# Attention and expert layer on one core: queries of the first batch apart, keys split by block, query rows by way of DRAM

## The chip, the cores and the metric

The kernel runs on one core of a Trainium2 chip. The metric is device time in microseconds (us) of one execution; the median of three executions stands for the kernel. The core has the engines PE (TensorE, matrix products), DVE (VectorE), ACT (ScalarE) and POOL (GpSimd), each of which works through its own list of instructions in order, and SP, which here only issues transfers. DMA transfers are issued from SP, ACT and POOL. "Landing" is the time from a transfer's issue to its completion.

## The reference

x is (4, 256, 128), the context (4, 1601, 128), the mask (4, 1, 256, 1601). There are 16 heads of 8 columns, and a feed-forward layer of 8 experts with 512 hidden columns, of which the two best are mixed for each row.

```python
def _L0_xattn_ref(q, k, v, mask, Wq, bq, Wk, bk, Wv, bv, Wo, bo):
    qh = _split_heads(q @ Wq + bq)
    kh = _split_heads(k @ Wk + bk)
    vh = _split_heads(v @ Wv + bv)
    scores = jnp.einsum('bhqd,bhkd->bhqk', qh, kh) / jnp.sqrt(jnp.float32(D))
    scores = scores + mask * -1000000000.0
    attn = jax.nn.softmax(scores, axis=-1)
    out = jnp.einsum('bhqk,bhkd->bhqd', attn, vh)
    out = out.transpose(0, 2, 1, 3).reshape(q.shape[0], -1, D)
    return out @ Wo + bo

x = x + _L0_xattn_ref(_layernorm(x, axis=-1), ctx_1024, ctx_1024, mask, Wq, bq, Wk, bk, Wv, bv, Wo, bo)
x = x + _L0_ffn_ref(_layernorm(x, axis=-1), Wp, sim_matrix, temperature, W1, b1, W2, b2)
```

## The kernel before, in words

**The loop.** The work is cut into 4 batches of 52 slots. A slot is one group of 4 heads (hg, 4 of them) with one chunk of 128 keys (ch, 13 of them, the last with 65). In a slot PE makes the scores of the 4 heads for all 256 queries (`scores`, L665), DVE adds the transposed mask and writes the sum to SBUF (`add_mask`, L1109), ACT takes the exponential (`exps`, L831), and some slots later PE multiplies with the values (`values`, L716). All four engines follow one written order: "misc" steps (transposes, projections, readings of PSUM) are placed at named slots by the table `during`, and for batch 0 by `first_batch`. The feed-forward work of a batch is done in the slots of the next batch (L737, L747), that of the last batch after the loop.

**Scores in bf16 parts.** Keys and queries are split into three bf16 parts whose sum is the f32 value, and six products of parts are summed in one matrix product of 51 rows: 6 times 8 rows of parts, and 3 rows of ones in `kstack` that meet the 3 parts of a shift in `qstack` (a bound on each row's largest score). So the parts have to be moved across partitions by DMA: `stack_keys(b, hg)` issues 12 transfers from SP (L394), `place_shift(b)` six from SP (L403), and POOL issues 96 for the queries (L518), 4 batches at once, by heads.

**The front.** Before slot 0 the list `before` runs: the biases are transposed, the context of batch 0 is transposed (ctxT, L580) and projected to keys (kT, L584); x of all batches is normalised (DVE L1213 to L1226, with a power on POOL, L473), transposed (xnT0) and projected to queries (q, L574, 2 blocks of 512 columns). DVE splits the queries (L962 to L967) and takes their absolute values (qabs, L968); the keys' largest absolute values (L927) and qabs give the bound `ub` (L936), from which the shift comes. ACT copies the first key part (L865), DVE subtracts it (L917), ACT copies the second (L868), DVE makes the third (L920), each over all 1601 columns. All four blocks of values (v, L591 and L976) and three mask blocks (maskT, L600 and L817) follow. POOL fills the rows of ones in `kstack` by two memsets over 3 partitions (L461), and PE's first step waits for these (`consts`, L564).

**SP's list** in order: context of batch 0, Wk, biases, masks 0 to 2 of batch 0, `stack_keys(0, 0)`, `place_shift(0)`, masks 3 to 6, context of batch 1, `stack_keys(0, 1)` to `(0, 3)`, W1, W2. Then for batch 1: masks 0 to 2, `stack_keys(1, 0)`, context of batch 2, `place_shift(1)`, masks 3 to 6, `stack_keys(1, 1)` to `(1, 3)`, and so on for the other batches. `stack_keys(b, 0)` waits for `ksplit_done`, which POOL raises at the end of `split_keys(b)`. PE has the mask steps of batch 1 at slots 42, 44, 46, 48 and 50 of batch 0; the step at slot 48 needs mask 3 of batch 1.

**POOL's list** in order: constants, the power for the first normalisation, the 96 query transfers, the output bias added to xs (L526), a wait for `sq_pool` (raised by DVE's `norm_sim`, which comes at slot 12) and the power that follows (L529), then for each batch `split_keys` (L480 to L492, waits at L482 for `ub` of that batch, slot 26), `split_shift` (L503 to L506) and three small powers.

```python
                            pool.dma_start(qstack[row:row + times * (HD - 1) + 1:times, :, pair],
                                           qpart[qp][head * HD:(head + 1) * HD, :].rearrange("d (b s) -> d b s", b=B)
                                           ).then_inc(qs_in[hg], 16)
```

Of the kernel before, what the change touches and what calls it, by code (L numbers as in the profile page):

```python
# [17 lines left out]
ALU = mybir.AluOpType  # L18
# [35 lines left out]
def layer(nc, x, ctx_kv, mask, Wq, bq, Wk, bk, Wv, bv, Wo, bo, Wp, sim, temp, W1, b1, W2, b2, out):  # L54
# [10 lines left out]
    QDMAS = 4 * len(TERMS)  # L65
# [5 lines left out]
    NT = B * TT  # L71
    FC = F // P
# [9 lines left out]
    before = [("bias", 0, 0)] + [("ctxT", 0, i) for i in range(NK4)] + [("kT", 0, i) for i in range(NK4)] + \  # L82
        [("xnT0", 0, i) for i in range(NT // 4)] + [("q", 0, i) for i in range(B * S // BANK)] + \
        [("shift", 0, 0)] + [("v", 0, i) for i in range(NK4)] + [("maskT", 0, i) for i in range(MB)]
# [4 lines left out]
                   (26, "simT", 0, 0), (28, "WpT", 0, 0), (30, "WpSim", 0, 0)]  # L89
# [10 lines left out]
    def by_act(step):  # L100
        return step[0] in SCALAR_KINDS
# [52 lines left out]
    taken_at = {g + 1: n // NCH for g, tiles in values_in.items() for n in tiles if n % NCH == NCH - 1}  # L154

    with ExitStack() as ctx:
# [99 lines left out]
        def attempt(ctx, exact):  # L256
# [30 lines left out]
            x_in, w_in, ctx_in, w1_in, w2_in = (sem(n) for n in ("x_in", "w_in", "ctx_in", "w1_in", "w2_in"))  # L287
            mask_in = [sem(f"mask_in{i}") for i in range(MB)]
            k_in, q_in = sem("k_in"), sem("q_in")
            kcopy_done, krest_done, qsplit_done = sem("kcopy_done"), sem("krest_done"), sem("qsplit_done")  # L290
            ks_in = [sem(f"ks_in{i}") for i in range(HG)]
            qs_in = [sem(f"qs_in{i}") for i in range(HG)]
# [65 lines left out]
            def _(sp):  # L358
                def load_ctx(b):
                    full = (NCH - 1) * P  # L360
                    if b > 0:

                        sp.wait_ge(misc_full, number["ctxT", b - 1, NK4 - 1] + 1)
                    sp.dma_start(ctx_nat[:, 0:NCH - 1, :],
                                 ctx_kv[b, 0:full, :].rearrange("(c p) d -> p c d", p=P)).then_inc(ctx_in, 16)
                    sp.dma_start(ctx_nat[0:KEYS[-1], NCH - 1, :], ctx_kv[b, full:KV, :]).then_inc(ctx_in, 16)
# [12 lines left out]
                def stack_keys(b, hg):  # L379
# [38 lines left out]
                for b in range(B):  # L418
                    if b == 0:
                        sp.dma_start(w1[:, :, :], W1.rearrange("e d f -> d e f")).then_inc(w1_in, 16)  # L420
                        for hg in range(HG):
                            sp.wait_ge(qs_in[hg], 16 * QDMAS)

                        sp.wait_ge(qabs_done, 1)
# [21 lines left out]
            def _(pool):  # L446
                chain = [0]

                def link(ins):
# [3 lines left out]

                link(nc.gpsimd.memset(ident[:, :], 0.0))
                nc.gpsimd.affine_select(out=ident[:, :], in_=ident[:, :], compare_op=ALU.not_equal, fill=1.0, base=0,
                                        pattern=[[-1, P]], channel_multiplier=1).then_inc(consts, 1)
                link(nc.gpsimd.memset(minus_half[:, :], -0.5))
                link(nc.gpsimd.memset(euler[:, :], math.e))

                for a in range(2):  # L460
# [12 lines left out]
                nc.gpsimd.tensor_tensor(rstd[:, :], var_eps[:, :], minus_half[:, :], ALU.pow).then_inc(rstd_ready, 1)  # L473
# [25 lines left out]
                def split_shift(b):  # L499
                    pool.wait_ge(dve_took, by_vector[number["shift", b, 0]])  # L500

                    pool.wait_ge(shift_in, 16 * 2 * PARTS * b)
# [7 lines left out]
                for hg in range(HG):  # L510
                    for qp, kp in sorted((qp, kp) for kp, qp in TERMS):

                        pool.wait_ge(qsplit_done, qp + 1)
# [804 lines left out]
```

## Time and profile before

| what | us |
|---|---|
| runs | 476.05, 474.96, 470.97 |
| median | 474.96 |
| profiled execution, whole | 476.83 |
| its span, first to last instruction | 475.2 |
| DVE starts on slot 0 | 52.24 |
| PE busy | 393.8 (83% of the span) |
| DVE busy | 368.1 (77%) |
| ACT busy | 309.4 (65%) |
| POOL busy | 122.9 (26%) |

The span is 1.6 us shorter than the execution around it. Busy shares are means over the front, 208 slots and a tail, which have different limits; a wait is read at its place in the span. In a row of a timeline the columns are start, duration of the whole piece, engine, line, operation, the tile written and the tiles read, shapes, count of instructions, and in square brackets the idle time before it with what ended it.

### The profile page before, as it was taken

Reading aid. Unit: us, or ns where it says so; the run is one execution under the profiler, and the core shown is the slowest. Engines: PE = TensorE matmul, PEld = TensorE weight load, DVE = VectorE, ACT = ScalarE, POOL = GpSimd, SP = SyncE. Lnnn points to the kernel's source line nnn. Section 1 sums busy time; section 2 is a strip of 40 time slices with the busy share of each in tenths; the row PEclk is TensorE's granted clock in tenths of the full one; section 3 lists DMA queues with packets and bytes.
Section 4 is the critical chain, followed back from the end, with each engine's and each line's share of the span. In section 5 each row is a group of like instructions: output and inputs, shape, how many; then the busy total and the mean of one; then the engine's idle time right before and its main releaser. Section 6 shows DMA issues by size and latency. Waiting matters only on the chain.

```text
span 475.2 us, 9551 instructions
## 1 busy us (share of the span) xinstructions
PE 393.8 (83%) x3686; PEld 223.3 (47%) x3686; DVE 368.1 (77%) x590; ACT 309.4 (65%) x382; POOL 122.9 (26%) x221
## 2 busy tenths in 40 slices
PE   0815698678888989999998979999979799988893
PEld 0504233223343545554663536654745455366783
DVE  3395599889799598988977888889988998946332
ACT  1302497669577588578975795778957885964250
POOL 9269999480000016500000129000000000001000
PEclk9977589789899898999998979999999999999897
DMA  7023754924534000233332000223410000000000
GB/s 220 0 42 59 199 102 88 359 79 111 119 65 110 0 1 2 46 103 85 66 63 73 1 1 4 52 68 65 80 31 2 1 1 1 2 1 12 0 1 15
DMA packets 27693, 27.75 MB, mean 58 GB/s; under 512 B 6022, under 2 KB 21756, under 8 KB 27644
## 3 DMA queue, kind: packets, MB, share of 16 engines
q1 hardware_dynamic: 22492, 24.58, 21.3%
q0 software_dynamic: 3072, 1.59, 1.8%
q10 hardware_dynamic: 2080, 0.93, 0.8%
q8 instruction: 30, 0.49, 0.4%
q14 instruction: 19, 0.16, 0.1%
HBM read 15.04 MB, written 0.52 MB: 33 GB/s over the span
## 4 chain that ended last, share of the span: by engine, by line
PE 64%; DVE 19%; issue 7%; ACT 3%; POOL 2%; SPq 2%; DMA 1%; DVEq 0%; POOLq 0%; ACTq 0%
PE pv L716 17%; PE ffn L747 13%; PE ffn L737 10%; PE score L665 10%; DVE tiles L1109 9%; PE misc L600 3%; PE misc L584 3%; POOL kstack L461 2%; PE misc L591 2%; DVE kmax L927 1%; DVE hid L1178 1%; DMA mask_nat<-in_mask_Bx1xSxS_ff_dram 1%; SPq L394 1%; SPq L403 1%; PE score L584 1%
## 5 line engine op out<-in xcount | busy, mean ns | idle before, releaser
L1109 DVE TENSOR_TENSOR tiles<-score,maskT 128x1024 f32<-128x1024 f32 (+1 forms) x208 | 248.5, 1218 | 29.6 <-PE score L665 17.9
L831 ACT ACTIVATE tiles<-tiles 128x1024 f32<-128x1024 f32 (+1 forms) x208 | 210.1, 1052 | 26.4 <-DVE tiles L1109 24.7
L716 PE MATMUL pv<-tiles,vals 128*9 128x256 f32 (+1 forms) x1664 | 116.8, 402 | 0.1
L665 PE MATMUL score<-qstack,kstack 51*128 51x256 bf16 (+1 forms) x832 | 85.2, 289 | 10.0 <-DVE tiles L1109 9.7
L747 PE MATMUL ffn<-w,hid 128*128 128x128 f32 x512 | 68.3, 286 | 2.1 <-DVE xs L1195 1.3
L737 PE MATMUL ffn<-xn2T,w 128*128 128x256 f32 x256 | 67.7, 401 | 1.6 <-DVE hid L1178 1.5
L747 PEld LDWEIGHTS ffn<-w,hid 128*128 128x128 f32 x512 | 62.7, 197 | 8.8 <-issue 5.6
L665 PEld LDWEIGHTS score<-qstack,kstack 51*128 51x128 bf16 (+1 forms) x832 | 25.6, 97 | 75.9 <-issue 39.4
L716 PEld LDWEIGHTS pv<-tiles,vals 128*9 128x9 f32 (+1 forms) x1664 | 36.4, 92 | 49.0 <-issue 24.7
L535 POOL TENSOR_TENSOR rstd<-var_eps,minus_half 128x2 f32<-128x2 f32 x4 | 2.8, 707 | 210.3 <-DVE var_eps L1029 210.3
L518 POOL DMA_DIRECT2D qstack<-hid x96 | 52.4, 556 | 12.5 <-DVE hid L962 12.5
L737 PEld LDWEIGHTS ffn<-xn2T,w 128*128 128x128 f32 x256 | 45.9, 194 | 15.0 <-issue 6.3
L840 ACT ACTIVATE hid<-ffn,bias_cols 128x256 f32<-128x256 f32 x48 | 20.2, 471 | 37.6 <-PE ffn L737 36.5
L1195 DVE SCALAR_TENSOR_TENSOR xs<-ffn,comb,xs 128x128 f32<-128x128 f32 x64 | 22.3, 348 | 23.6 <-PE ffn L747 22.5
L851 ACT ACTIVATE hid<-hid 128x1024 f32<-128x1024 f32 x32 | 31.8, 1048 | 3.4 <-DVE hid L1178 2.8
L1178 DVE TENSOR_TENSOR hid<-ffn,bias_cols 128x512 f32<-128x512 f32 x40 | 26.9, 687 | 8.6 <-PE ffn L737 8.1
L600 PE MATMUL misc<-ident,mask_nat 128*128 128x128 f32 (+1 forms) x92 | 17.2, 312 | 12.3 <-DMA mask_nat<-in_mask_Bx1xSxS_ff_dram 9.8
L817 ACT ACTIVATE maskT<-misc 128x512 f32<-128x512 f32 (+1 forms) x25 | 14.0, 559 | 19.0 <-PE misc L600 19.0
L485 POOL TENSOR_TENSOR kT<-kT,kpart 128x128 f32<-128x128 f32 (+1 forms) x39 | 14.9, 421 | 23.0 <-DVE ub L936 23.0
L600 PEld LDWEIGHTS misc<-ident,mask_nat 128*128 128x128 f32 (+1 forms) x92 | 11.3, 155 | 18.2 <-issue 12.4
L809 ACT ACTIVATE kT<-misc,bias_cols 128x512 f32<-128x512 f32 (+1 forms) x13 | 7.8, 601 | 17.8 <-PE misc L584 17.8
L584 PE MATMUL misc<-ctxT,wk 128*128 128x512 f32 (+1 forms) x26 | 14.8, 655 | 0.6 <-DVE onat L1015 0.4
(162 smaller groups left out, 278.0 us busy)
## 6 DMA issues: line engine op xcount, KB each, us to landing
mask_nat<-in_mask_Bx1xSxS_ff_dram SPq DMA_DIRECT2D x24, 256.0 KB, 3.1
kstack<-kpart SPq DMA_DIRECT2D x64, 75.0 KB
kstack<-kpart SPq DMA_DIRECT2D x64, 50.0 KB
ctx_nat<-in_ctx_dram SPq DMA_DIRECT2D x4, 768.0 KB
w<-in_L_ffn_W_dram SPq DMA_DIRECT2D x1, 2048.0 KB, 8.6
kstack<-kpart SPq DMA_DIRECT2D x64, 25.0 KB
qstack<-hid POOLq DMA_DIRECT2D x96, 16.0 KB, 2.3
xs<-in_x_dram ACTq DMA_DIRECT2D x1, 512.0 KB, 7.1
```

The source lines that it names most:

```text
L518: pool.dma_start(qstack[row:row + times * (HD - 1) + 1:times, :, pair], qpart[qp][head * HD:(head + 1) * HD, :].rearrange("d (b s) -> d b ...
L584: last = nc.tensor.matmul(misc[:, 0:k1 - k0], wk[:, :], ctxT[:, k0:k1], start=True, stop=True)
L600: last = nc.tensor.transpose(misc[0:k, at:at + P], mask_nat[:, n4 % MB, t, j * P:j * P + k], ident[:, :])
L665: last = nc.tensor.matmul(to[0:k, a * BANK + j * S:a * BANK + (j + 1) * S], kstack[rt, pair, ch * P:ch * P + k], qstack[rt, b, pair], star ...
L716: last = nc.tensor.matmul(pv[32 * j:32 * j + HD + 1, 0:S], vals[0:k, ch, 4 * hg + j, :], tiles[0:k, g % NB, at:at + S], start=(ch == 0), s ...
L737: last = nc.tensor.matmul(bank[:, j * S:(j + 1) * S], w1[:, h * HALF + e, c * P:(c + 1) * P], xn2T[:, :], start=True, stop=True)
L747: last = nc.tensor.matmul(bank[:, 0:D], hid[:, e * FC + c, part * P:(part + 1) * P], w2[:, (h * HALF + e) * FC + c, :], start=(c == 0), st ...
L831: nc.scalar.activation(tiles[0:k, g % NB, :], tiles[0:k, g % NB, :], ACT.Exp).then_inc(exp_done, 1)
L851: nc.scalar.activation(layer_e, layer_e, ACT.Gelu).then_inc(gelu_done, 1)
L1109: return nc.vector.tensor_tensor(tiles[0:k, buffer, :].rearrange("p (h s) -> p h s", h=4), scores[0:k, :].rearrange("p (h s) -> p h s", h= ...
L1178: nc.vector.tensor_tensor(hid[:, e * FC + 2 * part:e * FC + 2 * part + 2, :], ffn[(b * UNITS + place[unit]) % 2][:, :].rearrange("p (c s) ...
L1195: nc.vector.scalar_tensor_tensor(out=xs[:, n2, :], in0=ffn[n % 2][:, 0:D], scalar=comb[:, t, g_e:g_e + 1], in1=xs[:, n2, :], op0=ALU.mult, ...
```

## The change

- In the front only batch 0's queries are normalised, transposed, projected and split (2 row tiles in place of 8). x comes in two transfers. The other 6 row tiles are normalised on DVE ahead of the first value block, and transposed and projected in slots 5, 9, 11 and 13 of batch 0, read by ACT; DVE splits them in slots 15 to 18, 768 columns at a time.
- Query parts are written to a scratch tensor in DRAM (3 transfers for batch 0, later 3 for batches 1 to 3) and read back into `qstack` by rows, 2 transfers for each of 6 terms and each batch: 12 for batch 0 in the front, 36 for the others. All are issued by POOL. The 36 stand behind POOL's wait for `sq_pool`, and ahead of `split_keys(1)`. `norm_sim`, which raises `sq_pool`, goes from slot 12 to slot 24.
- Batch 0's keys are split block by block, as each block of 512 columns stands in PSUM: ACT writes the first part from PSUM, DVE the rest from PSUM, ACT the second part, DVE the third.
- The context comes in four transfers with a semaphore each; a block is projected when its own transpose has been read.
- The rows of ones are a memset of 3 rows of 1601 bf16 and two transfers; PE's first step waits for the identity matrix alone.
- `place_shift` has 3 transfers in place of 6. Value blocks 1 to 3 of batch 0 go into slots 3, 6 and 8.

```diff
-    QDMAS = 4 * len(TERMS)
...
+    QTILES = [(0, TT), (TT, 3 * TT), (3 * TT, NT)]
+    REST_SLOT = 15
...
-                   (26, "simT", 0, 0), (28, "WpT", 0, 0), (30, "WpSim", 0, 0)]
+                   (5, "xnT0", 0, 1), (9, "xnT0", 0, 2), (11, "q", 0, 1), (13, "q", 0, 2),
+                   (29, "simT", 0, 0), (31, "WpT", 0, 0), (33, "WpSim", 0, 0)]
...
     def by_act(step):
+        if step[1] == 0 and step[0] in ("kT", "xnT0", "q"):
+            return step[0] != "kT" and step[2] > 0
...
+    q_dram = nc.dram_tensor("q_scratch", [PARTS, P, B * S], BF16, kind="Internal").ap()
...
+                    for i in range(NK4 - 1):
...
+                        sp.dma_start(ctx_nat[:, c0:c1, :],
+                                     ctx_kv[b, c0 * P:c1 * P, :].rearrange("(c p) d -> p c d", p=P)
+                                     ).then_inc(ctx_in[i], 16)
+                    sp.dma_start(ctx_nat[0:KEYS[-1], NCH - 1, :], ctx_kv[b, full:KV, :]).then_inc(ctx_in[NK4 - 1], 16)
...
-                            sp.wait_ge(*((kcopy_done, kp + 1) if kp < PARTS - 1 else (ksplit_done, 1)))
+                            sp.wait_ge(*((k0_done, NK4), (k1_done, NK4), (ksplit_done, 1))[kp])
...
-                        for a in range(2):
-                            row = RT * a + i
-                            sp.dma_start(qstack[row:row + 1, b], shift_part[i][a:H:2, :]).then_inc(shift_in, 16)
+                        sp.dma_start(qstack[i:i + RT + 1:RT, b], shift_part[i][:, :]).then_inc(shift_in, 16)
...
-                        sp.wait_ge(qabs_done, 1)
+                        sp.wait_ge(qabs_done, 2)
...
+                ones = tiles[0:PARTS, BUFFERS - 1, :].bitcast(BF16)[:, 0:KV]
...
+                for a in range(2):
+                    pool.dma_start(kstack[RT * a:RT * a + PARTS, :, :], each_row(ones, PAIRS)).then_inc(ones_in, 16)
                 link(nc.gpsimd.memset(euler[:, :], math.e))
...
-                    nc.gpsimd.memset(kstack_flat[RT * a:RT * a + PARTS, :].bitcast(U32),
-                                     0x3F803F80).then_inc(consts, 1)
-                pool.wait_ge(consts, 3)
                 link(nc.gpsimd.memset(blk[:, :], 1.0))
...
+                def send_queries(b0, b1, first):
+                    for qp in range(PARTS):
+                        pool.wait_ge(qsplit_done, first + qp + 1)
+                        pool.dma_start(q_dram[qp, :, b0 * S:b1 * S],
+                                       qpart[qp][:, b0 * S:b1 * S]).then_inc(q_out[first + qp], 16)
+                    for b in range(b0, b1):
+                        for qp, kp in sorted((qp, kp) for kp, qp in TERMS):
+                            pool.wait_ge(q_out[first + qp], 16)
+                            times = PARTS - kp
+                            for a in range(2):
+                                row = RT * a + ROW0[kp] + qp
+                                heads = q_dram[qp, a * HD:(a + 1) * HD, b * S:(b + 1) * S]
+                                heads = bass.AP(heads.tensor, heads.offset,
+                                                [list(heads.ap[0]), [2 * HD * B * S, PAIRS], list(heads.ap[1])])
+                                pool.dma_start(qstack[row:row + times * (HD - 1) + 1:times, b], heads
+                                               ).then_inc(qs_in[b], 16)
...
+                send_queries(0, 1, 0)
+                pool.wait_ge(ve_ready, 2)
+                nc.gpsimd.tensor_tensor(rstd[:, TT:NT], var_eps[:, TT:NT], minus_half[:, TT:NT],
+                                        ALU.pow).then_inc(rstd_ready, 1)
...
                 pool.wait_ge(sq_pool, 1)
                 nc.gpsimd.tensor_tensor(tiny[0:E, 3:4], tiny[0:E, 2:3], minus_half[0:E, 0:1],
                                         ALU.pow).then_inc(rsim_ready, 1)
+                send_queries(1, B, PARTS)
...
-                        pe.wait_ge(ctx_in, 32 * (b + 1))
+                        pe.wait_ge(ident_ready, 1)
+                        pe.wait_ge(ctx_in[i], 16 * (b + 1))
...
-                        pe.wait_ge(act_took, by_scalar[number["ctxT", b, NK4 - 1]])
+                        if b == 0:
+                            pe.wait_ge(k_in, 16 * 4)
+                        pe.wait_ge(act_took, by_scalar[number["ctxT", b, i]])
...
                 def stacked(b, hg):
                     pe.wait_ge(ks_in[hg], 16 * KDMAS * (b + 1))
-                    if b == 0:
-                        pe.wait_ge(qs_in[hg], 16 * QDMAS)
                     if hg == 0:
-                        pe.wait_ge(shift_in, 16 * 2 * PARTS * (b + 1))
+                        pe.wait_ge(ones_in, 16 * 2)
+                        pe.wait_ge(qs_in[b], 16 * QDMAS)
+                        pe.wait_ge(shift_in, 16 * PARTS * (b + 1))
...
+                def second_part(i):
+                    act.wait_ge(krest_done, i + 1)
+                    k0, k1 = i * BANK, min((i + 1) * BANK, KV)
+                    nc.scalar.activation(kpart[1][:, k0:k1], kT[:, k0:k1], ACT.Copy).then_inc(k1_done, 1)
...
+                        if b == 0:
+                            if i == 0:
+                                act.wait_ge(dve_took, by_vector[number["bias", 0, 0]])
+                            act.wait_ge(misc_full, n + 1)
+                            nc.scalar.activation(kpart[0][:, k0:k1], misc[:, 0:k1 - k0], ACT.Identity,
+                                                 bias=bias_cols[:, EF + 1:EF + 2]).then_inc(k0_done, 1)
+                            if i > 0:
+                                second_part(i - 1)
+                            if i == NK4 - 1:
+                                second_part(i)
+                            return
...
+                def first_keys(i, bank):
+                    k0, k1 = i * BANK, min((i + 1) * BANK, KV)
+                    dve.wait_ge(k0_done, i + 1)
+                    nc.vector.scalar_tensor_tensor(out=kT[:, k0:k1], in0=bank[:, 0:k1 - k0],
+                                                   scalar=bias_cols[:, EF + 1:EF + 2], in1=kpart[0][:, k0:k1],
+                                                   op0=ALU.add, op1=ALU.subtract).then_inc(krest_done, 1)
+                    dve.wait_ge(krest_done, i + 1)
+                    dve.sem_inc(dve_took, 1)
+                    link(nc.vector.tensor_reduce(kmax4[:, i:i + 1], kpart[0][:, k0:k1], AX_X, ALU.max,
+                                                 apply_absolute_value=True))
+                    if i == NK4 - 1:
+                        nc.vector.tensor_reduce(kmax[:, :], kmax4[:, 0:NK4], AX_X, ALU.max).then_inc(kstat_done, 1)
+                        bound(0)
+                    for j in [i - 1] * (i > 0) + [i] * (i == NK4 - 1):
+                        dve.wait_ge(k1_done, j + 1)
+                        k0, k1 = j * BANK, min((j + 1) * BANK, KV)
+                        link(nc.vector.tensor_tensor(kpart[2][:, k0:k1], kT[:, k0:k1], kpart[1][:, k0:k1], ALU.subtract))
+                    if i == NK4 - 1:
+                        dve.sem_inc(ksplit_done, 1)
...
+                def norm_first(n0, n1, nth):
...
+                    chain[0] += n1 - n0
+                    dve.wait_ge(dve_step, chain[0])
+                    nc.vector.tensor_scalar(var_eps[:, n0:n1], moments[:, n0:n1, 1], LN_EPS, None,
+                                            ALU.add).then_inc(ve_ready, 1)
...
+                def scale_first(n0, n1, nth):
+                    dve.wait_ge(rstd_ready, nth)
+                    for n in range(n0, n1):
+                        nc.vector.tensor_scalar(xn1[:, n * D:(n + 1) * D], xs[:, n, :], moments[:, n, 0:1],
+                                                rstd[:, n:n + 1], ALU.subtract, ALU.mult).then_inc(xn1_ready, 1)
...
+                    if kind == "kT" and i == 0:
+                        scale_first(0, TT, 1)
                     if kind == "v" and i == 0:
+                        dve.wait_ge(x_in, 16)
+                        norm_first(TT, NT, 2)
+                        scale_first(TT, NT, 2)
                         dve.wait_ge(w_in, 16 * 8)
-                    if n > 0:
...
                         add_mask(g)
-                        if b == 0 and slot == 12:
+                        if b == 0 and slot == 24:
                             norm_sim()
-                        if b == 0 and slot == 25:
+                        if b == 0 and REST_SLOT <= slot <= REST_SLOT + PARTS:
+                            if slot == REST_SLOT:
+                                dve.wait_ge(act_took, by_scalar[number["q", 0, len(QTILES) - 1]])
+                            split_queries(1, B, PARTS, slot - REST_SLOT)
+                        if b == 0 and slot == 27:
```

On POOL, from the first normalisation's power to the end of the first `split_keys`, the kernel before has these rows (hid is the memory that holds the query parts; q_scratch is the tensor in DRAM):

```order
L473 TENSOR_TENSOR rstd<-var_eps,minus_half 128x8
L518 DMA qstack<-hid 8x4x256 x96
L526 TENSOR_TENSOR xs<-xs,bo_all 128x1024
L529 TENSOR_TENSOR tiny<-tiny,minus_half 8x1
L480 CAST kpart<-kT 128x1601
L485 TENSOR_TENSOR kT<-kT,kpart 128x128 x12
```

and the changed kernel these:

```order
L482 TENSOR_TENSOR rstd<-var_eps,minus_half 128x2
L489 DMA q_scratch<-hid 128x256 x3
L500 DMA qstack<-q_scratch 8x8x256 x12
L540 TENSOR_TENSOR rstd<-var_eps,minus_half 128x6
L546 TENSOR_TENSOR xs<-xs,bo_all 128x1024
L549 TENSOR_TENSOR tiny<-tiny,minus_half 8x1
L489 DMA q_scratch<-hid 128x768 x3
L500 DMA qstack<-q_scratch 8x8x256 x36
L508 CAST kpart<-kT 128x1601
L513 TENSOR_TENSOR kT<-kT,kpart 128x128 x12
```

The 96 transfers ahead of the power on tiny have become 3 and 12 ahead of it, and 3 and 36 between it and the first key cast.

On DVE, slots 13 to 24 of batch 0, the kernel before has these rows after its slot 12 (tiles is the masked score of a slot, tiny the scratch of `norm_sim`):

```order
L1093 RECIPROCAL tiny<-tiny 128x1
L1094 TENSOR_TENSOR junk<-sim_rows 8x128
L1095 TENSOR_REDUCE tiny<-junk 8x1
L1096 TENSOR_SCALAR tiny<-tiny 8x1
L1109 TENSOR_TENSOR tiles<-score,maskT 128x1024 x6
L1169 COPY osum<-pv 128x256
L1109 TENSOR_TENSOR tiles<-score,maskT 128x1024
```

and the changed kernel these after its slot 12 (w is the memory of W2, which holds the f32 queries, hid that of their parts):

```order
L1174 TENSOR_TENSOR tiles<-score,maskT 128x1024 x3
L982 CAST hid<-w 128x768
L1174 TENSOR_TENSOR tiles<-score,maskT 128x1024
L985 TENSOR_TENSOR hid<-w,hid 128x768
L986 CAST hid<-hid 128x768
L1174 TENSOR_TENSOR tiles<-score,maskT 128x1024
L989 TENSOR_TENSOR hid<-hid 128x768
L1174 TENSOR_TENSOR tiles<-score,maskT 128x1024
L992 SCALAR_TENSOR_TENSOR qabs<-w 128x768
```

The four instructions of `norm_sim` are gone from here (they follow slot 24), and five over 768 columns stand between the masked scores of slots 15 to 18.

## Rows read from the trace of the kernel before

**Rows 1.** Page, the chain that ended last, share of the span by engine.

```profile
PE 64%; DVE 19%; issue 7%; ACT 3%; POOL 2%; SPq 2%; DMA 1%; DVEq 0%; POOLq 0%; ACTq 0%
```

**Rows 2.** Chain in order of time: start us, us, what.

```profile
7.28 5.44 POOL kstack L461
...
47.49 2.90 DMA mask_nat<-in_mask_Bx1xSxS_ff_dram
...
117.42 2.81 DMA mask_nat<-in_mask_Bx1xSxS_ff_dram
```

**Rows 3.** Timeline of SP, 0 to 75 us.

```profile
24.78 18.56 SPq L394 DMA_DIRECT2D kstack<-kpart  x12
43.39 4.05 SPq L403 DMA_DIRECT2D qstack<-shift_part  x6
47.49 4.52 SPq L375 DMA_DIRECT2D mask_nat<-in_mask_Bx1xSxS_ff_dram  x4
```

**Rows 4.** Timeline of PE, 0 to 75 us.

```profile
12.86 0.29 PE L565 MATMUL misc<-ident,bias_rows 34*128 34x34 f32 x1 [12.86 <-POOL kstack L461]
...
16.79 3.75 PE L584 MATMUL score<-ctxT,wk 128*128 128x512 f32 x4 [0.78 <-ACT ctxT L800]
...
37.53 2.08 PE L591 MATMUL misc<-wv,ctxT 128*128 128x128 f32 x8
```

**Rows 5.** Timeline of DVE, 0 to 60 us.

```profile
7.96 1.65 DVE L1213 BATCH_NORM_STATS2 stats<-xs 128x6 f32<-128x128 f32 x8 [6.00 <-DMA xs<-in_x_dram]
...
15.26 2.14 DVE L1226 TENSOR_SCALAR hid<-xs,moments,rstd 128x128 f32<-128x128 f32 x8 [1.63 <-POOL rstd L473]
...
26.69 0.69 DVE L962 CAST hid<-w 128x1024 bf16<-128x1024 f32 x1
27.41 1.23 DVE L964 TENSOR_TENSOR hid<-w,hid 128x1024 f32<-128x1024 f32 x1
...
41.39 0.67 DVE L976 TENSOR_TENSOR vals<-misc,bv_all 128x512 f32<-128x512 f32 x1
...
52.24 1.23 DVE L1109 TENSOR_TENSOR tiles<-score,maskT 128x1024 f32<-128x1024 f32 x1 [8.79 <-issue]
```

**Rows 6.** Windows: stretch, its length, busy us of each engine (count), granted clock, DMA.

```profile
50.00:60.00 10.00, 7.86 (x46) 3.65 (x50) 6.66 (x6) 5.95 (x9) 10.00 (x20) 0.50 0.78 209
60.00:70.00 10.00, 9.86 (x112) 3.71 (x109) 9.57 (x13) 9.03 (x11) 10.00 (x20) 0.83 0.53 97
```

**Rows 7.** The query transfers' line, L518: durations, then landing.

```profile
L518 POOL DMA_DIRECT2D qstack<-hid x96: 547/547/1046, 27.7 to 79.6; - x96
...
DMA to landing us min/median/max: 1.8/2.3/6.2
```

**Rows 8.** Timeline of DVE, 50 to 130 us.

```profile
86.30 2.35 DVE L1109 TENSOR_TENSOR tiles<-score,maskT 128x1024 f32<-128x1024 f32 x2
...
121.35 1.23 DVE L1109 TENSOR_TENSOR tiles<-score,maskT 128x1024 f32<-128x1024 f32 x1 [1.08 <-PE score L665]
```

**Rows 9.** Timeline of POOL, 75 to 165 us.

```profile
83.98 1.52 POOL L480 CAST kpart<-kT 128x1601 bf16<-128x1601 f32 x1 [0.91 <-ACT kT L809]
91.49 4.95 POOL L485 TENSOR_TENSOR kT<-kT,kpart 128x128 f32<-128x128 f32 x13 [5.99 <-DVE ub L936]
...
98.11 4.96 POOL L492 TENSOR_TENSOR kpart<-kT,kpart 128x128 bf16<-128x128 f32 x13
```

**Rows 10.** Timeline of SP, 50 to 165 us.

```profile
103.15 8.88 SPq L394 DMA_DIRECT2D kstack<-kpart  x12
112.07 0.44 SPq L364 DMA_DIRECT2D ctx_nat<-in_ctx_dram  x1
112.55 0.71 SPq L366 DMA_DIRECT2D ctx_nat<-in_ctx_dram  x1
113.30 4.07 SPq L403 DMA_DIRECT2D qstack<-shift_part  x6
117.42 3.97 SPq L375 DMA_DIRECT2D mask_nat<-in_mask_Bx1xSxS_ff_dram  x4
```

More of the change, by code:

```diff
@@ L507, in split_shift @@
                                             ALU.subtract).then_inc(shift_ready, 1)
[L510 to L520 removed]
+                send_queries(0, 1, 0)
+                pool.wait_ge(ve_ready, 2)
+                nc.gpsimd.tensor_tensor(rstd[:, TT:NT], var_eps[:, TT:NT], minus_half[:, TT:NT],
+                                        ALU.pow).then_inc(rstd_ready, 1)
                 bov = bass.AP(bo_all[:, :].tensor, bo_all[:, :].offset,
@@ L861, in _ @@
                     misc_step(n, kind, b, i)
-                    if kind == "kT" and i == NK4 - 1:
-                        act.wait_ge(act_took, by_scalar[n])
-                        nc.scalar.activation(kpart[0][:, :], kT[:, :], ACT.Copy).then_inc(kcopy_done, 1)
-                    if kind == "shift":
-                        act.wait_ge(krest_done, 1)
-                        nc.scalar.activation(kpart[1][:, :], kT[:, :], ACT.Copy).then_inc(kcopy_done, 1)
                 for b in range(B):
@@ new lines, in split_queries @@
+                def split_queries(b0, b1, first, part):
+                    cols = slice(b0 * S, b1 * S)
+                    if part == 0:
+                        nc.vector.tensor_copy(qpart[0][:, cols], qs[:, cols]).then_inc(qsplit_done, 1)
+                    elif part == 1:
+                        dve.wait_ge(qsplit_done, first + 1)
+                        link(nc.vector.tensor_tensor(qrest[:, cols], qs[:, cols], qpart[0][:, cols], ALU.subtract))
+                        nc.vector.tensor_copy(qpart[1][:, cols], qrest[:, cols]).then_inc(qsplit_done, 1)
+                    elif part == 2:
+                        dve.wait_ge(qsplit_done, first + 2)
+                        nc.vector.tensor_tensor(qpart[2][:, cols], qrest[:, cols], qpart[1][:, cols],
+                                                ALU.subtract).then_inc(qsplit_done, 1)
+                    else:
+                        nc.vector.scalar_tensor_tensor(out=qabs[:, cols], in0=qs[:, cols], scalar=-1.0, in1=qs[:, cols],
+                                                       op0=ALU.mult, op1=ALU.max).then_inc(qabs_done, 1)
@@ L970, in misc_step @@
+                        dve.wait_ge(dve_took, by_vector[number["bias", 0, 0]])
+                        nc.vector.tensor_scalar(qs[:, 0:S], misc[:, 0:S], INV_SQRT_D, bias_cols[:, EF:EF + 1],
+                                                ALU.mult, ALU.add).then_inc(dve_took, 1)
+                        dve.wait_ge(dve_took, by_vector[n])
+                        for part in range(PARTS + 1):
+                            split_queries(0, 1, 0, part)
                     elif kind == "v":
@@ L1228, in _ @@
                 for n, (kind, b, i) in enumerate(before):
-                    if kind == "shift":
-                        for part in range(NK4):
-                            key_extremes(0, part)
-                        split_keys_first()
+                    if kind == "kT" and i == 0:
+                        scale_first(0, TT, 1)
                     if kind == "v" and i == 0:
+                        dve.wait_ge(x_in, 16)
+                        norm_first(TT, NT, 2)
+                        scale_first(TT, NT, 2)
```

142 lines of the change are left out of this document (61 added, 81 removed).

## The prediction

> **What bounds the kernel now.** I read the chain that ended last first. By engine it is PE 64% and DVE 19% [rows 1]: most of it is the loop, where PE and DVE take turns, so what one of the two saves there is worth something and what POOL or SP saves is not. In order of time the same chain shows two places where something else holds everything up [rows 2]. In the front it runs through POOL's memsets of the rows of ones, the second of which ends at 12.7, and later through a mask transfer issued at 47.49. And in the loop it goes once more through a mask transfer, issued at 117.42.
>
> SP's timeline explains the first place [rows 3]. The 12 key transfers begin at 24.78 and take 18.56, the six shift transfers 4.05 more, and only then, at 47.49, can the mask transfer go that slot 0 needs. DVE starts on slot 0 at 52.24 [rows 5], 4.75 after that issue. So the front lasts 52 us and SP's list sets its end. The 12 transfers don't need 18.56: the same 12 of batch 1 take 8.88 when nothing is waited for [rows 10]. The rest is waiting for key parts, and these are late because PE does nothing until 12.86, released by the memsets [rows 4].
>
> SP's later timeline explains the second place [rows 10]. The mask transfer of 117.42 stands behind the shift transfers (113.30), two context transfers, and the 12 key transfers of 103.15. Those wait for POOL's key split: its last part runs from 98.11 for 4.96 [rows 9]. The masked score of slot 48 follows at 121.35 [rows 8]. So there is no slack here: what POOL finishes later, slot 48 begins later. This is the place on which the forecast rests.
>
> **The front, part by part.** The memsets go. PE can then start when the context lands; x, 512 KB, had landed at 7.96 [rows 5]. The first key product also needs Wk and the biases, issued behind the context; I put it at 9.8 in place of 16.79 [rows 4], with 8 as the early bound. From that product to the first key transfer it was 8.0 us; now two query steps stand between the four products, and I take 10, so 19.8. With the split by blocks the second and third parts should be ready while the first four transfers go out, and the 12 take about 9.1: 28.9. (If they are not ready, up to 18.56 - 8.88 = 9.7 comes back.) Three shift transfers at 4.05/6 = 0.68 make 2.0: 30.9. With the same 4.75 to the first masked score, slot 0 starts at 35.6, which is 16.6 earlier.
>
> Beside this runs the new route of the queries. Their parts are ready at about 19.5; a write and its landing, some 2.5, lead to 22; 12 reads at 0.65 (below) to 29.8. Behind these on POOL stands the second normalisation's power, and for that DVE waits, with six scalings and a value block queued behind it; 4 us for all of this leads to 33.8. SP's list covers it by 2 us. At 1.09 a read and 2.2 a write it would be 43, and slot 0 would start there.
>
> **The loop of batch 0.** What left the front comes back in the slots. DVE gets five split instructions at three quarters of the width seen, 2 at 0.69 and 3 at about 1.23 [rows 5]: 0.75 x 5.07 = 3.8; and three value blocks, two of 0.67 and a short one: 1.6. PE gets those value blocks (a block at 2.08/2 to 2.08 [rows 4], so 2.3 to 4.5), 1.5 query products at 1.9 (3.75 for two [rows 4]) and six transposes, some 7 to 9 in all, in slots 3 to 13. Before, PE and DVE were busy for 9.86 and 9.57 of the 10 us from 60 [rows 6], so this isn't free. It lies between 5.4 (DVE's alone) and 14 (all in a row); I take 8 up to slot 24. `norm_sim` only moves within this stretch.
>
> **POOL's list, the decisive term.** Before, slot 24 was masked 35.2 after slot 0 began (86.30 + 2.35/2 - 52.24 [rows 8, 5]). Now `norm_sim` is ready at 35.6 + 35.2 + 8 = 78.8. Only then POOL passes its wait; a power, the first write and its landing take 4: 82.8. Then come the 36 reads, with `split_keys(1)` queued behind them, SP's key transfers behind that, and masks and PE behind SP.
>
> What is a read's issue worth? The transfers of before took POOL 547 ns each, nearly without exception [rows 7], with 32 rows of 512 bytes each. The new ones have 64 rows. Bounds: 0.547, if the price is by transfer, and 1.09, if it is by row. (Below 0.547 nothing in the trace speaks for it.) SP spends 0.44 on a context transfer of 1536 rows and 0.68 on a shift transfer of 8 [rows 10, 3], so there the issue is not by row. I take 0.65, near the row seen: 36 x 0.65 = 23.4, to 106.2.
>
> The Trainium skill, "DMA: Bandwidth & Descriptors", in its section on the anatomy of one DMA by the gpsimd path, says that generating descriptors is a small, variable part, and that many can be emitted before a further cost shows. By that the reads would cost 0.55, and the sum would be 3.7 lower. No row of this trace shows two sizes from POOL.
>
> The key split then takes 1.5 for the cast that was hidden before, as it ran ahead of the 5.99 of waiting for `ub`, and 11.6 as before (91.49 to 103.07) [rows 9]: with gaps 13.2, to 119.4. SP then needs 8.88 for keys, four context transfers in place of two (0.44 to 0.71 each, 2.1 in all) and 2.0 for three shift transfers: 132.4, where the mask transfer of slot 48 is issued. The masked score of slot 48 came 121.35 - 117.42 = 3.9 later: 136.3. Before it was at 121.35. So slot 48 is 15.0 late, although slot 0 is 16.6 early. PE stands still for some 15 us ahead of it. After the quiet stretch in the front the granted clock was 0.50 for ten us [rows 6], that is, its lower level of 1.2 GHz; I add 2 for such a restart. From there all is as before, since later batches send no queries in the loop.
>
> Sum: +17 on the profiled execution's 476.83, 493.8. That execution lies 1.9 above the median of 474.96; on the median it is 492.
>
> **Bounds of the sum.** Lowest: slot 0 at 33.5, 5.4 in the slots, reads at 0.547, 3 ahead of them, no restart: 33.5 + 35.2 + 5.4 + 3 + 19.7 + 13.1 + 13.0 + 3.9 = 126.8, which is +5, 480. Highest: slot 0 at 43, 11 in the slots, 8.6 ahead of the reads (three writes at 2.2), 39.4 for the reads: 43 + 35.2 + 11 + 8.6 + 39.4 + 13.2 + 13.0 + 3.9 = 167.3, which is +46 and with the restart 523.
>
> **Rivals.** (1) The front's gain stays. If POOL's reads are through before they matter, slot 48 comes when slots 24 to 47 let it: 16.6 gained, 8 given back in the slots, 466. The price decides: slot 48 is in time if the reads give up 15 of their 23.4, so below 0.23 us each. The row at 547 ns speaks against it; for it, only that the order of POOL's list may be passed in less time than I count. Chance 0.07. (2) The price goes by rows: 1.09 a read. Then queries hold up slot 0 as well, and the time is around 519. Chance 0.13. (3) The front isn't shortened as far: the key parts come late, since DVE has the query split between the blocks, and the 12 transfers stretch over their old 18.56; slot 0 starts at 45, and as the stall follows all the same, 501. Chance 0.10. (4) Everything lies at the low bounds and the loss stays within what can be told: around 478. Chance 0.06. The forecast has 0.64.
>
> **How the numbers follow.** A measurement of this kernel tells about 1%, 4.7 us, from no change. Faster by more: rival 1, 0.07. Within: rival 4, 0.06. Slower: the forecast and rivals 2 and 3, 0.87. The range runs from the low bound, 480, into rival 2 as far as 513; below it lie rivals 1 and 4, above it most of rival 2's far end.
>
> **What would show it.** In the changed profile: slot 0's masked score at about 36; POOL's first read behind `norm_sim` at about 83 and the 36 reads at 0.65 each; the first key cast of batch 1 right behind them, at about 106, with no wait for `ub`; SP's key transfers of batch 1 from about 119; then PE's mask step of slot 48 waiting for a mask transfer for some 15 us, with DVE, ACT and PE idle together. The forecast is wrong if that mask step does not wait, or if the reads take under 0.3 or over 0.9 each; the front's part is wrong if slot 0 starts later than 40.

## The result, and the profile after

The changed kernel takes 495.53 us (median of 10 runs, 491.88 to 498.79), the kernel before 476.13 beside it: a ratio of 1.0416, with a 95% interval of 1.037 to 1.0462. Medians are over all runs of a kernel, ratios leave out the runs in a slower state at a lower clock, so a ratio can differ a little from the quotient of two medians. The prediction was 492.0, and slower. The profiled execution of the changed kernel has a span of 497.2.

DVE's timeline of the changed kernel, the masked scores of slots 0 and 24, `norm_sim`'s last instruction, and the masked scores of slots 47 and 48 (start, duration, engine, line, operation, tiles, shapes, count, idle before):

```profile
39.77 1.22 DVE L1174 TENSOR_TENSOR tiles<-score,maskT 128x1024 f32<-128x1024 f32 x1 [1.94 <-issue]
...
83.38 1.22 DVE L1174 TENSOR_TENSOR tiles<-score,maskT 128x1024 f32<-128x1024 f32 x1
...
85.33 0.14 DVE L1161 TENSOR_SCALAR tiny<-tiny 8x1 f32<-8x1 f32 x1
...
114.13 1.22 DVE L1174 TENSOR_TENSOR tiles<-score,maskT 128x1024 f32<-128x1024 f32 x1
139.52 1.22 DVE L1174 TENSOR_TENSOR tiles<-score,maskT 128x1024 f32<-128x1024 f32 x1 [24.18 <-PE score L693]
```

Against [rows 5, 8]: slot 0 starts 12.5 earlier (39.77, before 52.24), slot 48 18.2 later (139.52, before 121.35). Just ahead of slot 48 DVE stands idle for 24.18 in one piece. Until slot 47 the change is a gain: 114.13, where the kernel before was at 119.06. POOL's and SP's timelines say what slot 48 waited for:

```profile
85.56 0.55 POOL L549 TENSOR_TENSOR tiny<-tiny,minus_half 8x1 f32<-8x1 f32 x1 [45.89 <-DVE tiny L1161]
86.07 1.73 POOL L489 DMA_DIRECT2D q_scratch<-hid  x3
88.61 19.96 POOL L500 DMA_DIRECT2D qstack<-q_scratch  x36 [0.81 <-DMA q_scratch<-hid]
108.56 1.54 POOL L508 CAST kpart<-kT 128x1601 bf16<-128x1601 f32 x1
110.19 4.95 POOL L513 TENSOR_TENSOR kT<-kT,kpart 128x128 f32<-128x128 f32 x13
...
116.80 4.91 POOL L520 TENSOR_TENSOR kpart<-kT,kpart 128x128 bf16<-128x128 f32 x13
```

```profile
22.76 10.38 SPq L408 DMA_DIRECT2D kstack<-kpart  x12
33.19 1.66 SPq L415 DMA_DIRECT2D qstack<-shift_part  x3
34.90 4.63 SPq L389 DMA_DIRECT2D mask_nat<-in_mask_Bx1xSxS_ff_dram  x4
...
121.79 8.89 SPq L408 DMA_DIRECT2D kstack<-kpart  x12
130.72 1.54 SPq L377 DMA_DIRECT2D ctx_nat<-in_ctx_dram  x3
...
134.54 4.79 SPq L389 DMA_DIRECT2D mask_nat<-in_mask_Bx1xSxS_ff_dram  x4
```

POOL idles 45.89, until `norm_sim` lets it pass. Then writes, 36 reads, and right behind them the first key cast of batch 1, without the wait for `ub` that stood there before [rows 9]: the bound had long been ready. SP's 12 key transfers begin when the key split ends, and the mask transfer comes out at 134.54 (before 117.42 [rows 10]). PE's row closes the chain; its idle time is the same stretch:

```profile
137.85 1.09 PE L628 MATMUL misc<-ident,mask_nat 128*128 128x128 f32 x4 [24.67 <-DMA mask_nat<-in_mask_Bx1xSxS_ff_dram]
```

This is the second place of [rows 2], where the same step waited 2.25 before:

```profile
120.36 0.63 PE L600 MATMUL misc<-ident,mask_nat 128*128 128x128 f32 x4 [2.25 <-DMA mask_nat<-in_mask_Bx1xSxS_ff_dram]
```

The engines' sums don't show it: DVE's busy time is 366.8 (before 368.1), PE's 401.1 (before 393.8). The work is nearly the same, and most of the loss is a wait.

### The profile page after: what moved, and what is told of

Its sections match the earlier page's. It is cut to its first block, busy times and chain, and to the rows that moved or that the text cites. A ratio compares the mean times of both kernels' runs of the same rounds, so it can differ in the third digit from the quotient of the medians.

```text
span 497.2 us, 9541 instructions
## 1 busy us (share of the span) xinstructions
PE 401.1 (81%) x3688; PEld 226.6 (46%) x3688; DVE 366.8 (74%) x601; ACT 310.7 (62%) x388; POOL 92.8 (19%) x181
## 4 chain that ended last, share of the span: by engine, by line
PE 58%; DVE 15%; POOL 7%; issue 6%; SPq 2%; ACT 2%; DMA 1%; DVEq 0%; ACTq 0%; POOLq 0%
PE pv L744 14%; PE ffn L775 13%; PE ffn L765 10%; PE score L693 9%; DVE tiles L1174 7%; POOL qstack L500 4%; PE misc L628 3%; PE misc L619 3%; PE misc L612 2%; SPq L408 2%; DVE hid L1243 1%; POOL kT L513 1%; POOL kpart L520 1%; DVE kmax L999 1%; PE misc L606 1%
## 5 line engine op out<-in xcount | busy, mean ns | idle before, releaser
L765 PEld LDWEIGHTS ffn<-xn2T,w 128*128 128x128 f32 x256 | 45.7, 194 | 15.1 <-issue 6.5
L1260 DVE SCALAR_TENSOR_TENSOR xs<-ffn,comb,xs 128x128 f32<-128x128 f32 x64 | 22.3, 348 | 24.4 <-PE ffn L775 23.4
L500 POOL DMA_DIRECT2D qstack<-q_scratch x48 | 26.7, 565 | 3.0 <-DMA q_scratch<-hid 3.0
L619 PE MATMUL misc<-wv,ctxT 128*128 128x128 f32 (+1 forms) x104 | 17.8, 318 | 0.5 <-DVE vals L1041 0.2
L513 POOL TENSOR_TENSOR kT<-kT,kpart 128x128 f32<-128x128 f32 (+1 forms) x39 | 14.8, 415 | 17.1 <-DVE ub L1008 17.0
```

The costliest lines, as they stand in the source:

```text
L619: last = nc.tensor.matmul(misc[0:k, j * P:(j + 1) * P], ctxT[:, c * P:c * P + k], wv[:, :], start=True, stop=True)
L765: last = nc.tensor.matmul(bank[:, j * S:(j + 1) * S], w1[:, h * HALF + e, c * P:(c + 1) * P], xn2T[:, :], start=True, stop=True)
L1260: nc.vector.scalar_tensor_tensor(out=xs[:, n2, :], in0=ffn[n % 2][:, 0:D], scalar=comb[:, t, g_e:g_e + 1], in1=xs[:, n2, :], op0=ALU.mult, ...
```

## The experiments

All are edits of the changed kernel, unless another is named. Times stand beside runs of the kernel before on the same chip.

**e1: `norm_sim` back at slot 12.**

```diff
-                        if b == 0 and slot == 24:
+                        if b == 0 and slot == 12:
                             norm_sim()
```

> norm_sim back at slot 12, all else as in the changed kernel. Theory (POOL's list decides): POOL no longer waits for slot 24 but only for the query split of slots 15 to 18, so its first write goes at about 67, the 36 reads end at about 92 instead of 108.5, slot 48 comes at about 123.5 instead of 139.5, and the time is about 16 lower, 479 to 480. Rival (the loss is the work that was put into the slots and the traffic by DRAM, wherever it is queued): slot 48 as late as before, 495.

Measured 478.78 beside 476.24: ratio 1.0075 (1.003 to 1.012). POOL's timeline of e1:

```profile
70.36 0.54 POOL L489 DMA_DIRECT2D q_scratch<-hid  x1 [1.43 <-DVE hid L989]
70.89 3.40 POOL L500 DMA_DIRECT2D qstack<-q_scratch  x6
75.19 16.57 POOL L500 DMA_DIRECT2D qstack<-q_scratch  x30 [0.90 <-DMA q_scratch<-hid]
91.76 1.54 POOL L508 CAST kpart<-kT 128x1601 bf16<-128x1601 f32 x1
```

The writes now wait for DVE's split alone, and the cast starts at 91.76 in place of 108.56, 16.8 earlier. PE's mask step of slot 48 follows:

```profile
120.79 1.09 PE L628 MATMUL misc<-ident,mask_nat 128*128 128x128 f32 x4 [7.21 <-DMA mask_nat<-in_mask_Bx1xSxS_ff_dram]
```

It starts 17.1 earlier, with a wait of 7.21 in place of 24.67, and the median falls by 16.8. All of the difference comes back in the time, so nothing else held slot 48 until then. The rival (the work in the slots is the loss) is out as the cause of most of it: that work is all still there.

**e2: only batch 1's reads ahead of the key split.**

```diff
+                    read_queries(b0, min(b1, b0 + 1), first)
+
+                def read_queries(b0, b1, first):
+
                     for b in range(b0, b1):
...
                         split_shift(b + 1)
+                        if b == 0:
+                            read_queries(2, B, PARTS)
```

> norm_sim at slot 24 as in the changed kernel; ahead of the key split POOL issues only the 12 reads of batch 1, the 24 of batches 2 and 3 follow the shift split. Theory: 24 x 0.555 = 13.3 leave the chain, the first key cast starts at about 95, slot 48 at about 126, time about 482. Rival (work and traffic): 495.

Measured 483.59: 1.0157 (1.0081 to 1.0233). POOL's timeline of e2:

```profile
88.85 6.71 POOL L504 DMA_DIRECT2D qstack<-q_scratch  x12 [0.81 <-DMA q_scratch<-hid]
95.56 1.54 POOL L512 CAST kpart<-kT 128x1601 bf16<-128x1601 f32 x1
...
111.27 13.28 POOL L504 DMA_DIRECT2D qstack<-q_scratch  x24
```

The first key cast starts 13.0 earlier. PE's mask step of slot 48:

```profile
126.10 1.08 PE L634 MATMUL misc<-ident,mask_nat 128*128 128x128 f32 x4 [12.46 <-DMA mask_nat<-in_mask_Bx1xSxS_ff_dram]
```

That is 11.8 earlier. The 24 reads take 13.28 where they stand now and cost little there, but not nothing: from the issue of the mask of slot 48 (121.71) to this step it is 4.39, in the changed kernel 3.31 and in e1 3.00, where no reads were issued just before. In e3 it is 4.61. That the reads beside it are the reason is likely and was not tested.

**e3: both edits.**

> Both edits. Theory: the reads of batch 1 end at about 77, before the keys of batch 1 are even there, so the key split waits for the bound of slot 26 again as before, is done at about 100, and slot 48 comes at about 118 (its own pace would be 115.4); 21 to 22 lower than the changed kernel, about 474, that is 2 below the kernel before. Rival (the gain of the front is given back by the work in the slots): 480 or more.

Measured 472.45: 0.9922 (0.9887 to 0.9957), faster than the kernel before. POOL's and PE's timelines of e3:

```profile
80.76 1.52 POOL L512 CAST kpart<-kT 128x1601 bf16<-128x1601 f32 x1 [1.39 <-ACT kT L857]
87.51 4.95 POOL L517 TENSOR_TENSOR kT<-kT,kpart 128x128 f32<-128x128 f32 x13 [5.23 <-DVE ub L1014]
```

```profile
116.87 1.09 PE L634 MATMUL misc<-ident,mask_nat 128*128 128x128 f32 x4 [3.00 <-DMA mask_nat<-in_mask_Bx1xSxS_ff_dram]
```

The wait for `ub` is back (5.23, before 5.99 [rows 9]): the queries no longer stand in the key split's way. So something of the front's gain is real, and the place of the reads in POOL's list had turned it into a loss. What is left is small: slot 0 is masked 13.6 earlier than before (38.64 for 52.24), slot 24 only 3.0 (83.28 for 86.30). Most of the gain goes between these two slots, where the moved work now stands.

**e4: the rows of ones later.** Their two transfers wait until batch 0's rows are normalised.

```diff
-                for a in range(2):
-                    pool.dma_start(kstack[RT * a:RT * a + PARTS, :, :], each_row(ones, PAIRS)).then_inc(ones_in, 16)
...
+                pool.wait_ge(xn1_ready, TT)
+                for a in range(2):
+                    pool.dma_start(kstack[RT * a:RT * a + PARTS, :, :], each_row(ones, PAIRS)).then_inc(ones_in, 16)
                 send_queries(0, 1, 0)
```

> The two transfers of the rows of ones go out only when batch 0's rows are normalised (about 13), all else as in the changed kernel. Theory A (these transfers, 24 runs each on few DMA engines, clog the engines and hold up the issue on ACT and SP): ACT's issue of wp falls from 4.7 to under 1, the table load from 12.1 to 7 or 8, the first key product from 14.1 to 12, slot 0 from 39.8 to about 37.5, time 2 lower. Theory B (more transfers in flight, as context and x go in pieces): the 4.7 stays, the time stays at 495.

ACT's timeline, of the changed kernel and then of e4:

```profile
4.97 4.71 ACTq L910 DMA_DIRECT2D wp<-in_L_ffn_Wp_dram  x1
9.71 1.48 ACTq L910 DMA_DIRECT2D wo<-in_L_xattn_Wo_dram  x1
11.22 0.83 ACTq L910 DMA_DIRECT2D tiny<-n_L_ffn_temperature_dram  x1
12.08 1.28 ACT L834 ACT_TABLE_LOAD   x1 [12.08 <-issue]
```

```profile
4.96 0.38 ACTq L911 DMA_DIRECT2D wp<-in_L_ffn_Wp_dram  x1
5.38 0.45 ACTq L911 DMA_DIRECT2D wo<-in_L_xattn_Wo_dram  x1
5.86 0.94 ACTq L911 DMA_DIRECT2D tiny<-n_L_ffn_temperature_dram  x1
6.83 1.28 ACT L835 ACT_TABLE_LOAD   x1 [6.83 <-issue]
```

Theory A holds, and for more than expected. With the ones late, ACT no longer stands still in the issue of wp, its table load starts 5.3 earlier, the first key product starts at 9.45 in place of 14.12, and DVE masks slot 0 at 34.78 in place of 39.77 (38.69 in e10, a second profile of the changed kernel). SP's three first masks are issued in 1.41 in place of 6.68. The time came to 493.46, a ratio of 1.0383 (1.0289 to 1.0478): that can't be told from the changed kernel by times alone; PE's mask step of slot 48 came at 133.64, 4.2 earlier. The other profiles bear it out: the issue of wp takes 3.1 to 4.7 in all seven with the ones early, and 0.38 in e7 and 0.37 in e8, which have them late.

**e5: the second normalisation out of the front** (sums after slot 0, scaling after slot 3).

```diff
                     if kind == "v" and i == 0:
-                        dve.wait_ge(x_in, 16)
-                        norm_first(TT, NT, 2)
-                        scale_first(TT, NT, 2)
                         dve.wait_ge(w_in, 16 * 8)
...
                         add_mask(g)
+                        if b == 0 and slot == 0:
+                            dve.wait_ge(x_in, 16)
+                            norm_first(TT, NT, 2)
+                        if b == 0 and slot == 3:
+                            scale_first(TT, NT, 2)
```

> The changed kernel, but the normalisation of the other six row tiles goes out of the front: its sums follow slot 0 on DVE, its scaling slot 3. So slot 0 no longer waits for POOL's front reads and the power behind them. Theory (two ends meet: the first value block is ready at 37.83, the mask transfer of slot 0 lands at 37.7): slot 0 stays at 39.8 within 0.3, time 495. Rival (the queries' way alone sets slot 0): DVE's 2.4 of waiting and the 1.6 of scaling leave the front, slot 0 at 36 to 37.5.

Measured once, it took 497.67. PE's mask step of slot 0, in the changed kernel and then in e5:

```profile
38.04 1.09 PE L628 MATMUL misc<-ident,mask_nat 128*128 128x128 f32 x4 [5.07 <-DVE vals L1041]
```

```profile
37.09 1.09 PE L628 MATMUL misc<-ident,mask_nat 128*128 128x128 f32 x4 [4.94 <-DMA mask_nat<-in_mask_Bx1xSxS_ff_dram]
```

The releaser changes from DVE's value block to the mask transfer, and the step hardly moves: 0.95, more than the 0.3 I had set, but no more than the front moves by itself. e5 masks slot 0 at 38.82; the changed kernel does so at 39.77 in one profile and at 38.69 in another (e10), and with the same front e1 and e3 at 38.39 and 38.64. Two waits ended together there, and taking this one away brings nothing. Taking away the other alone was not tried.

**e6: e3 with the mask of slot 48 ahead of the context and shift transfers in SP's list.**

```diff
+                        load_mask(b + 1, MB, MB + 1)
                         if b + 2 < B:
                             load_ctx(b + 2)
                         place_shift(b + 1)
-                        load_mask(b + 1, MB, NM2)
+                        load_mask(b + 1, MB + 1, NM2)
```

> e3 (both edits), and in SP's list mask 3 of the next batch goes ahead of the context and the shift transfers of that batch. Theory (the mask of slot 48 stands behind 3.7 of other issues): the 3.0 that slot 48 still waits in e3 falls to under 0.5, time 3 lower than e3, about 469.5. Rival (the wait only moves to the shift of slot 52, or SP is held by the mask's own wait for slot 42): 472 as e3.

A miss: 473.18, ratio 0.9966 (0.9938 to 0.9995), no better than e3. PE's mask steps of slots 48 and 50 in e6:

```profile
113.68 0.66 PE L635 MATMUL misc<-ident,mask_nat 128*128 128x128 f32 x4 [1.09 <-DVE onat L1087]
...
117.71 0.63 PE L635 MATMUL misc<-ident,mask_nat 128*128 128x128 f32 x4 [1.73 <-DMA mask_nat<-in_mask_Bx1xSxS_ff_dram]
```

At slot 48 the wait for the mask is gone, as the theory had it; what is left there is a wait for DVE. A new wait of 1.73 stands at slot 50, whose mask is still behind the context and shift transfers. Counting the masked scores on DVE, slot 48 is 3.8 ahead of e3, slot 50 3.0, slot 104 2.3 and slot 182 0.6. So the gain at slot 48 is given back, a part at slot 50 and most in later batches; by what there wasn't settled.

**e7 and e8: e6 with e4's edit, and that with e5's edit.**

> e6 and the transfers of ones late (the edit of e4). Theory: slot 0 is 4 to 5 earlier as in e4, at about 34, and nothing later gives it back, as slot 48 has no wait left: about 465. Rival (the gain is given back at slot 48 or by the keys of batch 1): 468 or more.

> e7 and the late normalisation (the edit of e5). Theory (two ends meet): slot 0 within 0.3 of e7, the work moved into the slots costs 0 to 2: 465 to 467. Rival (POOL's front reads set slot 0): 1.5 to 3 below e7.

e7 takes 469.32, 0.9889 (0.984 to 0.9938), e8 469.97, 0.9893 (0.9835 to 0.995), beside 475.08. e7 is 3.9 below e6, about what slot 0 gained (34.66 for 38.69); that it doesn't reach 465 is e6's miss once more. e8 has slot 0 at 35.30, 0.6 later than e7 where 0.3 was allowed, and is no faster, as for e5. e7 and e8 can't be told apart by times; both are about 1% below the kernel before, and the fastest versions here.

**e9: the kernel before with `norm_sim` at slot 24 alone; e10: the changed kernel again.**

> The kernel before with one part of the change alone: norm_sim at slot 24. Theory (the place of norm_sim costs only through the transfers queued behind it): POOL passes its wait at about 88.5 instead of 82.5, the first key cast of batch 1 is done by 91, just as the bound of slot 26 comes, the key split ends at about 103 as before: 475, no difference. Rival (norm_sim at slot 24 itself delays the key split of batch 1): slot 48 and the time 4 to 6 later.

> The changed kernel once more, on the chip of this call, for a second profile: 493 to 497; POOL's reads at 0.555 to 0.561 each, slot 48 at 138 to 140, and the granted clock of the last batch's slots again below 1.00 if that belongs to the kernel, at 1.00 if it belongs to the one execution.

e9: 476.58 beside 476.56, 1.0005 (0.9968 to 1.0042). Its POOL timeline:

```profile
88.22 0.57 POOL L529 TENSOR_TENSOR tiny<-tiny,minus_half 8x1 f32<-8x1 f32 x1 [6.37 <-DVE tiny L1096]
88.75 1.51 POOL L480 CAST kpart<-kT 128x1601 bf16<-128x1601 f32 x1
92.94 4.93 POOL L485 TENSOR_TENSOR kT<-kT,kpart 128x128 f32<-128x128 f32 x13 [2.68 <-DVE ub L936]
```

POOL waits 6.37 longer for `norm_sim`, and of the 5.99 of waiting for `ub` [rows 9] 2.68 are left: the later place was covered as long as nothing else stood behind it. (The bound itself came 1.4 later in this profile, and slot 48 with it, at 122.77; the time shows nothing of that.) So there the late wait costs nothing by itself. In the changed kernel both parts cost: against e3 the 24 reads without the late wait cost 6.3 (e1), the late wait with only batch 1's 12 reads behind it 11.1 (e2), and both together 23.1.

e10: 494.13, 1.0345 (1.0275 to 1.0416), with reads at 561 ns in the middle, slot 48 at 138.96 and PE's wait there at 24.27. The granted clock was again below 1.00 in the last batch; what follows from that is said below.

## Why the prediction was right

The way was right at every step: queries ahead of keys on POOL, keys ahead of masks on SP, the mask of slot 48 in front of PE. The terms, each against its measurement:

| term | predicted | measured |
|---|---|---|
| first key product | 9.8 | 14.12 |
| from it to the first key transfer | 10 | 8.64 |
| 12 key transfers of the front | 9.1 | 10.38 |
| slot 0 masked | 35.6 | 39.77 |
| from there to `norm_sim` done | 43.2 | 45.7 |
| from there to the first read | 4 | 3.1 |
| 36 reads | 23.4 | 19.96 |
| key split | 13.2 | 13.2 |
| SP, keys to the mask's issue | 13.0 | 12.75 |
| from there to slot 48 masked | 3.9 | 4.98 |
| slot 48 masked | 136.3 | 139.52 |

The sum came out 3.2 early at slot 48. The front (4.2), the slots (2.5) and the last step (1.1) were put too low, the reads (3.4), the step before them (0.9) and SP's part (0.3) too high. So the way was right by reasoning, and that the number came so near is in part luck.

**The front** is the term that was off most, by 4.2; slot 0 at 39.77 only just kept the bound of 40 that I had set for it. I put the first key product at 9.8 by the landing of x and let nothing stand in ACT's way. It was ACT that was late: its transfers stuck in the issue until 12, so its first reading of PSUM came at 13.4. e4 shows the cause, and with it gone the product starts at 9.45. There too it comes right behind ACT's readings (they end at 9.21) and not behind a landing, so the nearness to my 9.8 is luck. The cover of 2 us that I gave the queries' way by SP's list was in fact none: writes took 2.3 to 3.9 to land, and value block and mask met at 37.8. e5 shows that the value block's part is worth nothing by itself.

**The slots** took 10.5 in place of 8, and 11.4 in e10. That is within the bounds of 5.4 and 14, but the sum of the highest bound used 11 for this term, not 14, and so was too narrow there. The stretch from slot 0 to slot 24 took back most of what the front had gained: 9.6 of 12.5.

**The reads** went by the transfer. Line L500 of the changed kernel (count, durations least, middle and most, then landing):

```profile
L500 POOL DMA_DIRECT2D qstack<-q_scratch x48: 561/561/615, 27.5 to 108.0; - x48
...
DMA to landing us min/median/max: 2.0/2.1/2.7
```

64 rows cost 561 ns, 32 rows 547 [rows 7], and the writes of 128 rows 564 in the middle. So the low bound was nearly the price, and rival 2 (by row) is out. The Trainium skill's "DMA: Bandwidth & Descriptors", in its section on the anatomy of one DMA by the gpsimd path, says that many descriptors can be emitted before a further cost shows. The trace agrees: twice the rows took 14 ns more.

**The stall** was called some 15 and is 24.67. Only its end had been worked out; its start had not. By itself slot 48 would have come at about 115, since slot 24 was masked at 83.4, 2.9 earlier than before. The 15 was slot 48's lateness against the kernel before, which is what the time shows.

**The restart** was priced at 2. The clock did fall: with PE idle from 113.2 on, the windows row of the changed kernel for the stall (columns as in [rows 6]) has the granted clock at 0.50, the lower of its two levels (1.2 GHz).

```profile
118.00:138.00 20.00, 0.15 (x1) 0.18 (x2) 0.00 (x0) 0.00 (x0) 5.80 (x14) 0.50 0.43 106
```

Its price was smaller than 2. From the mask's issue to slot 48 it took 1.1 more than before, of which 0.7 is in the transposes (1.09, before 0.63) and the scores (0.61, before 0.39). Slots 48 to 52 took 7.7, before 7.6; but that doesn't show that a low clock costs nothing, as the granted clock was low there before, too (0.57 from 121 to 125).

The rest of the profiled difference, 22.0 in span against 18.2 at slot 48, arises in the last batch. There the granted clock was between 0.69 and 0.97 in four windows of 10 us from 368 on, and 1.00 from 340 to 440 in the profile of before. The first of the four:

```profile
368.00:378.00 10.00, 6.83 (x60) 2.75 (x59) 8.25 (x15) 4.23 (x4) 0.70 (x1) 0.69 0.03 8
```

e10, the changed kernel again, shows such stretches as well, which by my own test would make them the kernel's. But e9, with the order of before, shows one too and has the time of before. The rows of e10 and then of e9:

```profile
390.00:400.00 10.00, 7.18 (x60) 3.80 (x49) 7.72 (x15) 9.94 (x11) 0.00 (x0) 0.66 0.01 2
```

```profile
370.00:380.00 10.00, 7.17 (x56) 3.88 (x49) 7.61 (x15) 9.94 (x11) 0.00 (x0) 0.66 0.01 2
```

So they don't come from the change, and the profile of before is the exception; why it has none stays open. Between e10 and e9 the spans are 19.8 apart, and the medians of the two kernels are 19.4 apart, near the 18.2 of slot 48.

Rival 1 failed where it was expected to, by the price of a read. Rival 3 was wrong too: the 12 transfers of the front took 10.38, not 18.56, so the split by blocks did what it should. Rival 4 (no loss to be told) is out by the time itself.

## What to carry to other kernels

An engine that is nearly idle over the whole span can still hold an in-order list that everybody waits for: count what is queued behind a wait on POOL or SP before putting transfers there, and follow it to the first step of PE that needs it. Work taken out of a front is only gained if it isn't queued again ahead of something without slack; here the same transfers, with 24 of them behind the key split and POOL let past its wait 12 slots earlier, turn +4% into -1%. Even so most of what left the front came back in the slots, so price the work at its new place before counting it as gained. And a wait found in a trace is worth what the next one behind it leaves: where two waits ended together, taking one away brought nothing.

## What was not expected of the hardware

Two small transfers of 3 rows by 8 copies (each 24 runs of 3202 bytes), issued at 3.4 into a full front, took 7.3 and 8.5 to land, and meanwhile single issues on other engines took 4.71 (wp on ACT) and 4.69 (one mask on SP) in place of 0.38 to 0.47. With the two transfers moved behind the front's loads, both were gone (e4). That this comes from 3 rows keeping only a few DMA engines busy, whose queues then fill, is argued and was not shown. The Trainium skill's "DMA: Bandwidth & Descriptors", in the section on why a DMA increments its semaphore by 16, says that a copy is spread over the largest number of engines, up to 16, that divides the slowest dimension of both sides, and that some copies by the gpsimd path are split by partitions instead. By either it would be 3 here, an estimate worked out from that rule. The traces hold the two transfers as 24 packets, of which at most 7 are in flight at once in the changed kernel and at most 6 in e4: that speaks for few engines, but doesn't tell how many, or that they are the reason.
